# Two columns of a graph attention, computed on GpSimd and ScalarE, with another order on every engine

### What does this kernel compute?

```python
def _L0_gnn_ref(inputs, adj, Wq, bq, Wk, bk, Wv, bv, Wo, bo):
    q, k, v = (inputs @ Wq + bq), (inputs @ Wk + bk), (inputs @ Wv + bv)   # each cut into 8 heads of 32
    logits = jnp.einsum('bqhd,bkhd->bhqk', q, k) / np.sqrt(HEAD_DIM)
    logits = jnp.where(adj > 0, logits, NEG_INF)
    out = jnp.einsum('bhqk,bkhd->bqhd', softmax(logits), v).reshape(bs, n, EMBED_DIM)
    return relu(out @ Wo + bo)
def _L1_gnn_ref(graph_input, adj, W, a1, a2):
    h = jnp.einsum('bnf,of->bno', graph_input, W)
    f1 = h @ a1
    f2 = h @ a2
    e = leaky_relu(f1 + jnp.swapaxes(f2, 1, 2), negative_slope=0.2)
    attn = softmax(jnp.where(adj == 0, NEG_INF, e), axis=2)
    return elu(jnp.einsum('bnm,bmf->bnf', attn, graph_input))
x = _layernorm(x + _L0_gnn_ref(x, adj, ...))
x = _layernorm(x + _L1_gnn_ref(x, adj, ...))
```

### What was edited?

The products for `f1` and `f2` leave VectorE: GpSimd multiplies a tile of `rows` with both rows of `w12` at once (4 operations of 128x512 a batch) and ScalarE sums each half with a copy that accumulates (8 operations of 128x256 a batch). At the beginning, the first adjacency is loaded ahead of `Wv`; the weights of the later layers are loaded after the first stacks of `q` and `k`; the two fills of `k_st` are in a function of their own that runs ahead of the second `low_part`, and the fold of the weights and what takes it are in stage 0 in place of stage -1. The loops of all five engines have a new order, and stages begin at another point of it; `graph_sum` of half 0 is now called one stage earlier. The diff, cut:

```diff
+            ("den", 0, -1), ("f2", 0, -2), ("av", 1, -3), ("qk", 0, 1), ("max", 0, 0), ("qk", 1, 1),
+            ("v", 0, 1), ("pT", 0, -2), ("den", 1, -1), ("pT", 1, -2), ("pT", 2, -2), ("pT", 3, -2),
+            ("qk", 2, 1), ("wo", 0, -1), ("wo", 1, -1), ("max", 1, 0), ("qk", 3, 1), ("av", 0, -2),
+            ("v", 1, 1),
...
+            def load_rest():
+
+                weight(g_p[:, 3, :], W1, d_wrest)
...
+                sp.dma_start(bo_row, bo.rearrange("(a d) -> a d", a=1)).then_inc(d_wrest, 16)
...
                 if b == 0 and i == 1:
+                    load_rest()
                     load_next(1)
...
+            sp.dma_start(adj_in[:], adj[0].rearrange("(t p) m -> p t m", p=P)).then_inc(d_adj, 16)
             weight(g_p[:, 2, :], Wv, d_wv)
...
-            sp.dma_start(adj_in[:], adj[0].rearrange("(t p) m -> p t m", p=P)).then_inc(d_adj, 16)
...
+            def graph_product(b, t):
+
+
+                if not here(b):
+                    return
+                pool.wait_ge(x1_done, b * NT + t + 1)
+                if b == 0:
+                    pool.wait_ge(c_w12, 1)
+                else:
+                    pool.wait_ge(pT_ready, b * NT)
+                pool.tensor_tensor(g_p[:, t, :].rearrange("p (k d) -> p k d", k=2),
+                                   rows[b % 2][:, t:t + 1, :].to_broadcast([P, 2, D]), w12[:],
+                                   ALU.mult).then_inc(prod_done, 1)
...
+                graph_product(s - 3, 2); add_keys(s - 2, 3, 3); graph_product(s - 3, 3); split_xT(s)
...
+                deviation1(s - 2); add_keys(s - 1, 3, 1); graph_product(s - 2, 0); graph_product(s - 2, 1)
...
+            def graph_column(b, t, k):
+
+                if not here(b):
+                    return
+                act.wait_ge(prod_done, b * NT + t + 1)
+                if b > 0:
+                    act.wait_ge(f2_ready, b)
+                part = g_p[:, t, k * D:(k + 1) * D]
+                act.activation(part, part, ACT.Copy, accum_out=f_col[:, k, t:t + 1]).then_inc(f_done, 1)
...
+                high_part(s, 3); normalise1(s - 2, 0); normalise1(s - 2, 1); weights(s - 1, 3, 3)
+                graph_column(s - 2, 0, 0); weights(s - 1, 4, 0); graph_column(s - 2, 0, 1); weights(s - 1, 4, 1)
+                graph_column(s - 2, 1, 0); divide(s - 3, 0); weights(s - 1, 4, 2); graph_column(s - 2, 1, 1)
+                split_xT(s + 1); weights(s - 1, 4, 3); graph_column(s - 2, 2, 0); weights(s - 1, 5, 0)
+                graph_column(s - 2, 2, 1); take_v(s, 1); weights(s - 1, 5, 1); graph_column(s - 2, 3, 0)
+                graph_column(s - 2, 3, 1); weights(s - 1, 5, 2); negative(s - 3, 0); leaky(s - 2, 0)
...
-                dve.tensor_tensor_reduce(g_p[:, 0, (n % 2) * D:(n % 2 + 1) * D], rows[b % 2][:, t, :],
-                                         w12[:, n % 2, :], 1.0, 0.0, ALU.mult, ALU.add,
-                                         f_col[:, n % 2, t:t + 1]).then_inc(f_done, 1)
...
+            def clear_rows():
                 dve.memset(k_st[0][3 * HD:KR, :, :].bitcast(F32), -1.0)
                 dve.memset(k_st[1][3 * HD:KR, :, :].bitcast(F32), -1.0)
+
+                dve.wait_ge(d_wrest, 112)
+                dve.wait_ge(c_pool, 1)
+                for k in range(3):
+                    for c in range(FT):
+                        n = FT * k + c
+                        dve.tensor_scalar(spread[:, n * P:(n + 1) * P], ones[:], ab_col[:, k, c:c + 1], None,
+                                          ALU.mult).then_inc(c_spread, 1)
+
+            def take_fold():
                 dve.wait_ge(c_fold, 1)
-                dve.tensor_copy(w12[:], o_bank[0][:].rearrange("p (k d) -> p k d", k=2))
+                dve.tensor_copy(w12[:], o_bank[0][:].rearrange("p (k d) -> p k d", k=2)).then_inc(c_w12, 1)
...
+                add_mask(s - 1, 7, 3); maximum(s, 19)
+                if s == 0:
+                    take_fold()
+                maximum(s, 20); moments2(s - 3, 0); maximum(s, 21); low_part(s + 1, 1); maximum(s, 22)
...
                 if s == -1:
-                    take_fold()
-                maximum(s + 1, 0); moments1(s - 1, 0); add_mask(s, 2, 3)
+                    clear_rows()
+                low_part(s + 1, 2); maximum(s, 31); residual(s - 1, 0); moments1(s - 1, 0); residual(s - 1, 1)
+                moments1(s - 1, 1); maximum(s + 1, 0); maximum(s + 1, 1); add_mask(s, 3, 3); maximum(s + 1, 2)
+                low_part(s + 1, 3); maximum(s + 1, 3); maximum(s + 1, 4); maximum(s + 1, 5); graph_invert(s - 2)
+                mask_keys(s + 1)
...
+                scores(s - 1, 4, 2); row_scores(s, 7); scores(s - 1, 4, 3); project_v(s, 1, 1); row_scores(s, 8)
+                weigh(s - 1, 3); row_scores(s, 9); scores(s - 1, 5, 0); row_scores(s, 10); scores(s - 1, 5, 1)
+                denominators(s - 1, 0); row_scores(s, 11); scores(s - 1, 5, 2)
+                if s == 0:
                     fold()
-                row_scores(s + 1, 0); scores(s, 2, 3); project_out(s - 1, 1, 0); weigh(s, 1)
-                row_scores(s + 1, 1); project_out(s - 1, 1, 1); row_scores(s + 1, 2); turn_max(s, 1)
-                scores(s, 3, 0); row_scores(s + 1, 3); scores(s, 3, 1); project(s + 1, 3, 0); scores(s, 3, 2)
-                row_scores(s + 1, 4); scores(s, 3, 3)
+                row_scores(s, 12); scores(s - 1, 5, 3); weigh(s - 1, 4); row_scores(s, 13); spread_f2(s - 2)
+                scores(s - 1, 6, 0); row_scores(s, 14); graph_sum(s - 3, 1, 0); scores(s - 1, 6, 1)
+                row_scores(s, 15); scores(s - 1, 6, 2); graph_sum(s - 3, 1, 1); project(s + 1, 0, 0)
+                scores(s - 1, 6, 3); row_scores(s, 16); project(s + 1, 0, 1); scores(s - 1, 7, 0)
+                row_scores(s, 17); turn_max(s, 0); weigh(s - 1, 5); row_scores(s, 18); scores(s - 1, 7, 1)
+                project(s + 1, 1, 0); row_scores(s, 19); scores(s - 1, 7, 2); project_v(s + 1, 0, 0)
+                scores(s - 1, 7, 3); project(s + 1, 1, 1); row_scores(s, 20); weigh(s - 1, 6); scores(s, 0, 0)
+                row_scores(s, 21); scores(s, 0, 1); weigh(s - 1, 7); row_scores(s, 22); scores(s, 0, 2)
+                row_scores(s, 23); scores(s, 0, 3); project_v(s + 1, 0, 1); row_scores(s, 24)
+                turn_graph(s - 2, 0); scores(s, 1, 0); row_scores(s, 25); denominators(s - 1, 1); weigh(s, 0)
+                scores(s, 1, 1); turn_graph(s - 2, 1); scores(s, 1, 2); turn_graph(s - 2, 2); row_scores(s, 26)
+                scores(s, 1, 3); turn_graph(s - 2, 3); row_scores(s, 27); project(s + 1, 2, 0); scores(s, 2, 0)
+                project(s + 1, 2, 1); row_scores(s, 28); scores(s, 2, 1); row_scores(s, 29); scores(s, 2, 2)
+                project_out(s - 1, 0, 0); row_scores(s, 30); scores(s, 2, 3); project_out(s - 1, 0, 1)
+                row_scores(s, 31); weigh(s, 1); scores(s, 3, 0); project_out(s - 1, 1, 0); scores(s, 3, 1)
+                project_out(s - 1, 1, 1); row_scores(s + 1, 0); scores(s, 3, 2); row_scores(s + 1, 1)
+                turn_max(s, 1); project(s + 1, 3, 0); scores(s, 3, 3); project(s + 1, 3, 1)
+                row_scores(s + 1, 2); weigh(s, 2); row_scores(s + 1, 3); graph_sum(s - 2, 0, 0)
+                row_scores(s + 1, 4); scores(s, 4, 0); row_scores(s + 1, 5); scores(s, 4, 1)
+                project_v(s + 1, 1, 0); graph_sum(s - 2, 0, 1); row_scores(s + 1, 6)
```

More of the change, by code:

```diff
@@ L201, in _, with weight @@
         def _(sp):
+            def weight(place, src, done):
+                sp.dma_start(place.rearrange("p (c o) -> p c o", c=FT),
+                             src.rearrange("(c p) o -> p c o", p=P)).then_inc(done, 16)
+            def load_rest():
+                weight(g_p[:, 3, :], W1, d_wrest)
+                sp.dma_start(wo[:], Wo.rearrange("(c p) o -> p c o", p=P)).then_inc(d_wrest, 16)
+                sp.dma_start(ab_col[:, 0, :], a1).then_inc(d_wrest, 16)
+                sp.dma_start(ab_col[:, 1, :], a2).then_inc(d_wrest, 16)
+                for c in range(FT):
+                    sp.dma_start(ab_col[:, 2, c:c + 1], bv[c * P:(c + 1) * P].rearrange("(p a) -> p a", a=1)).then_inc(d_wrest, 16)
+                sp.dma_start(bo_row, bo.rearrange("(a d) -> a d", a=1)).then_inc(d_wrest, 16)
             def load_xT(b):
@@ L267, in stack_max @@
                                  m_parts[r * HG:(r + 1) * HG, :].bitcast(F32)).then_inc(d_mrow, 16)
+                if b == 0 and g == 1:
+                    sp.wait_ge(c_zero, 1)
+                    sp.wait_ge(c_bias, 3)
+                    for r, part in ((0, b_high), (1, b_low)):
+                        sp.dma_start(bias_rows[r:r + 1, 0, :].bitcast(F32), part.bitcast(F32)).then_inc(d_rows, 16)
             def store(b):
@@ L283, in _ @@
             sp.dma_start(bk_col[:], bk).then_inc(d_wqk, 16)
+            sp.dma_start(adj_in[:], adj[0].rearrange("(t p) m -> p t m", p=P)).then_inc(d_adj, 16)
             weight(g_p[:, 2, :], Wv, d_wv)
[L285 to L291, removed]
```

(94 more changed lines are left out.)

9 lines of the change are left out of this document (5 added, 4 removed), and 4 rows, old and new, of the table M_ORDER.

### What does the profiler show before the change?

The page is one execution under the profiler, slowest core; times in us unless marked ns, Lnnn a source line. Parts: engine busy times, 40 slices in busy tenths (PEclk is TensorE's granted clock), DMA queues, the critical chain, the costliest instruction groups (busy, mean ns, idle before and its releaser), DMA issues. The chain is left out here.

```text
span 958.0 us, 16570 instructions
## 1 busy us (share of the span) xinstructions
PE 889.6 (93%) x4716; PEld 563.7 (59%) x4716; DVE 842.7 (88%) x2183; ACT 610.7 (64%) x1201; POOL 624.4 (65%) x568
## 2 busy tenths in 40 slices
PE   4388999999999999999999999999999999999754
PEld 3254555766666665766666665766666665745343
DVE  4687898999998999999999999999999999988752
ACT  1035557576767767576767767576767767576754
POOL 1026867777685867877685867877685867868611
PEclk9589999999999999999999999999999999999997
DMA  7578775656576675556576685655576674611001
GB/s 170 114 147 134 152 149 98 120 100 132 121 146 133 114 171 92 139 106 134 119 146 133 112 172 93 140 107 131 121 145 134 113 169 74 139 18 46 14 31 44
DMA packets 68684, 111.97 MB, mean 117 GB/s; under 512 B 5617, under 2 KB 23282, under 8 KB 68594
## 3 DMA queue, kind: packets, MB, share of 16 engines
q1 hardware_dynamic: 68594, 110.91, 58.0%
HBM read 51.65 MB, written 8.39 MB: 63 GB/s over the span
## 5 line engine op out<-in xcount | busy, mean ns | idle before, releaser
L439 ACT ACTIVATE probs<-score_bank 128x512 f32<-128x512 f32 x512 | 298.2, 598 | 160.1 <-PE score_bank L866 82.6
L590 DVE CUSTOM_DVE_ANT_0 a_bank<-a_bank,mask_a 128x512 f32<-128x512 f32 x512 | 353.2, 692 | 37.4 <-PE a_bank L840 34.8
L321 POOL TENSOR_TENSOR psums<-psums,probs 128x512 f32<-128x512 f32 x256 | 341.5, 1361 | 5.1 <-ACT probs L439 5.1
L317 POOL TENSOR_TENSOR psums<-probs 128x512 f32<-128x512 f32 x128 | 188.9, 1502 | 164.0 <-PE m_bank L892 148.4
L866 PE MATMUL score_bank<-q_st,k_st 98*128 98x512 f32 x512 | 278.2, 545 | 2.2 <-ACT probs L439 2.1
L840 PE MATMUL a_bank<-k_st,q_st 96*128 96x512 f32 x512 | 227.1, 445 | 26.7 <-DVE maxes L590 17.4
L840 PEld LDWEIGHTS a_bank<-k_st,q_st 96*128 96x128 f32 x512 | 98.4, 192 | 108.8 <-DVE maxes L590 63.8
L865 PE MATMUL score_bank<-mask_t,ident_bf 128*128 128x512 bf16 x384 | 149.0, 388 | 2.9 <-ACT probs L439 2.6
L882 PE MATMUL o_bank<-probs,v 128*32 128x512 f32 x1024 | 136.9, 607 | 0.7 <-ACT probs L439 0.7
L940 PE MATMUL m_bank<-rows,g_pT 128*128 128x256 f32 x512 | 122.0, 383 | 0.8 <-ACT g_pT L489 0.8
L866 PEld LDWEIGHTS score_bank<-q_st,k_st 98*128 98x128 f32 x512 | 100.6, 196 | 31.2 <-issue 11.7
(11 more groups left out here) (98 smaller groups left out, 1388.5 us busy)
## 6 DMA issues: line engine op xcount, KB each, us to landing
adj_in<-in_adj SPq DMA_DIRECT2D x16, 1024.0 KB, 8.5
q_st<-q_h SPq DMA_DIRECT2D x64, 256.0 KB, 7.1
k_st<-k_h SPq DMA_DIRECT2D x64, 256.0 KB, 5.6
adj_in<-in_adjT SPq DMA_DIRECT2D x16, 1024.0 KB, 5.2
xT_in<-in_xT SPq DMA_DIRECT2D x16, 512.0 KB, 7.7
q_st<-q_l SPq DMA_DIRECT2D x32, 256.0 KB, 6.7
k_st<-k_l SPq DMA_DIRECT2D x32, 256.0 KB, 7.0
rows<-in_x SPq DMA_DIRECT2D x16, 512.0 KB, 3.9
```

Of the source, the lines that this page charges most:

```text
L317: pool.tensor_tensor(psums[:, j, :], probs[(u - 1) % 2][:, j, :], probs[u % 2][:, j, :], ALU.add).then_inc(add_done, 1)
L321: pool.tensor_tensor(psums[:, j, :], psums[:, j, :], probs[u % 2][:, j, :], ALU.add).then_inc(add_done, 1)
L439: act.activation(probs[u % 2][:, j, :], score_bank[c % 2][:], ACT.Exp, scale=SCALE).then_inc(exp_done, 1)
L590: dve.tensor_tensor_reduce(a_bank[n % 2][:], a_bank[n % 2][:], mask_a[b % 2][:, t, :], 1.0, -3.0e38, ALU.add, ALU.max, maxes[:, t, h:h + 1 ...
```

### How long did it take before?

| what | value |
|---|---|
| time, median of 3 runs | 961.98 us (959.82 to 962.3) |
| profiled execution: its own time, its span | 959.76 us, 958.0 us |
| TensorE busy (matmul) | 889.6 us, 93% |
| VectorE busy | 842.7 us, 88% |
| ScalarE busy | 610.7 us, 64% |
| GpSimd busy | 624.4 us, 65% |
| granted clock of TensorE, mean | 0.977 |

### What did the forecast say?

TensorE was taken to bound the repeated stage at 53.9 us. From 962 us, 6.5 for the beginning and 4.5 for fewer waits for maxima were subtracted, giving 951 us, range 938 to 962 us.

### What happened to the run time?

Slower: a run takes 3.2% more time than it did.

The changed kernel takes 994.4 us (median; 990.7 to 997.9) against 962.1 us before: 1.0325 times as long, 95% interval 1.0298 to 1.0351. The profiled execution has a span of 996.1 us, 38.1 us more than before. Each ratio is against executions of the kernel before from the same session.

The account below looks back on a forecast made before the run.

Parts of the forecast that it names:

- The bound: Repeated stage: TensorE always under way from 200 to 800 us, 53.9 us a stage; no other engine reaches that.
- VectorE's relief: Repeated stage: 8 reductions of 510 ns leave VectorE, 4.7 us with accumulator reads; it falls from 51 to about 46 us.
- the sizes of the moved work: Each stage: GpSimd gets 4 products at about 1.37 us, 5.5 us; ScalarE 8 passes at about 0.59 us, 4.7 us.
- I take 0.3 us a stage: Repeated stage: weight loads wait less for maxima, 27.7 us in 11.1 stages, mostly hidden; gain 4 to 5 us in all.
- The rival named in the prediction: Repeated stage: new work delays buffer release, TensorE switches more; 0.7 us a stage more, 967 us; slower by over 0.3%: 0.14.
- The beginning: Before the repeated stages: first maximum starts near 33 us instead of 40.4, as k_st fills move; 6 to 7 us gained.
- the drain: After the repeated stages: length holds; columns come about 2 us later, an earlier graph sum gives that back.
- the rival's second way: Repeated stage: TensorE switches more often between kinds of product, part of the rival's 0.7 us a stage; slower by over 0.3%: 0.14.

### Why was the prediction wrong?

The prediction was 951 us, 938 to 962, three in four for faster. Measured were 994.4 us, 3.25% slower. The main cause is the repeated stage: 57.2 us in place of 53.9, 36 us over 11 stages, mostly because of two places in the new orders at which TensorE stands, 1.1 us each in the mean.

- **The bound was read rightly, VectorE's relief was not.** TensorE was under way without a gap from 200 to 800 us, VectorE, GpSimd and ScalarE were not full, and the sizes of the moved work were near: products 1.53 us (1.37 forecast), column passes 0.42 us and 0.2 for the accumulator (0.59 forecast). But VectorE was to fall from 51 to about 46 us a stage, and by its 521.5 us in that stretch it is still busy 49.7. Its share fell from 95% to 87% mostly because the stage grew. Three kinds of its operations grew in the mean from 400 to 800 us: the last step of the elu from 0.68 to 1.23 us, the row mask from 1.52 to 2.33, the key mask from 1.22 to 1.73. The first step of the elu fell from 1.13 to 0.68.
- **The step that failed** is "I take 0.3 us a stage" of gain: it took the sum of work per engine for the question and put the effect of the new orders at nothing, without walking through them. With TensorE saturated and fed by engines that take their calls in a fixed order, the question was which call stands in front of which. In place of a gain of 0.3 us each stage grew by 3.3.
- **One call among the DMA issues is the first part.** In the new order the load of `rows`, which waits for an elu late in the stage, stands before the copies of k into `k_st`. In one steady stage k's data was ready at 608.3 us and its copy issued at 613.0; ScalarE then waited 3.6 us for its landing before it could write the next `k_h`, and TensorE stood 1.5 us for the bank behind it. With the two calls exchanged and nothing else the kernel took 979.1 us, the stage 55.8.
- **The second part is a mask in the wrong place.** The row mask took 2.33 us and an elu 1.77 in one block between two maxima, because GpSimd ran seven key sums in a row beside them; with GpSimd idle they take 1.22 and 0.68. TensorE stood 1.1 us. The kernel before had both operations beside a run of eleven key sums, but apart (0.68 and 1.52 us), and TensorE did not stand; so it is the block together with the run that costs. Moving the elu behind the maximum gained nothing (999.0 us alone, 980.0 with the stack moved), since it, or its first step, still waited in that run. Moving the mask to just before the run, besides the stack, brought it to 1.24 us, the stage to 54.5 us and TensorE's idle time to none; the kernel took 973.9 us, for its early stages were 6 us slower with the mask there. How long an operation of VectorE was held up followed the operation of GpSimd beside it: up to 1.2 us beside key sums of 1.28, and 1.6 us (a reduction of 2.06 us in place of 0.42) beside one of 2.38 us. This is as the Trainium skill has it, "SBUF — State Buffer", in the section "SBUF: two separate sides": VectorE and GpSimd take one pair of ports as an exclusive lock for a whole instruction, for VectorE where it runs in a two-port mode or has two SBUF inputs (the latter only against a GpSimd operation that reads SBUF). The trace agrees: the maxima, with one input from PSUM, kept their 0.69 us under the same key sums. Not every operation with two SBUF inputs was held up, though: in the same run the first step of an elu took 0.68 us.
- **The rival named in the prediction had the right sign, but not the main mechanism.** It gave 0.7 us a stage by the new work between exponentials and key sums and by more switches of TensorE between kinds of product, and 967 us. With only the columns put back on VectorE, in the new orders, both of TensorE's waits were still there, so the moved work did not make them; that kernel took 1063.6 us and the stage 62.7: there the reductions stood beside GpSimd's work (up to 2.06 us each), TensorE had two more waits, 2.9 us together, and its granted clock fell to 0.57 for 4 us. With only the columns moved, in the old orders, it took 1041.3 us, because `f2` came 3.2 us too late for TensorE's old place for it. In these placements the move alone and the orders alone each cost more than both together; the two misplaced calls of the new orders made most of the loss.
- **The beginning was right, and the drain was not.** The first maximum came at 32.6 us in place of 40.4 (forecast: near 33). By batch 4 the two kernels were level again, 229.2 against 229.6 us, but TensorE had then made 28 matmuls more (977 against 949), about 5 us of work at 294 a stage of 53.9 us, an estimate. Of the 7.4 us, 4.4 went between batches 1 and 2, with 16 of these matmuls. It is the new orders and not the moved columns that do this: that step took 48.2 us with the columns put back on VectorE, and 43.9 with only the columns moved, as before. The drain, said to hold its length, had 28 matmuls less to make and yet took 2.5 us more, at a granted clock of 0.88 against 0.95; no run tells which call is at fault there.

The stage went from 57.17 us to 55.84 with the k copies ahead, to 54.52 with the mask moved as well, against 53.90 before: of the 3.3 us, 1.3 are shown for the copies and 1.3 for the mask, and 0.6 stay open. In that remainder TensorE is always under way. It changes from the other products to float32 ones 23 times a stage and not 20. That is the rival's second way, and the size is near its 0.7 us, but no run isolates it.

### What carries over to other kernels?

Where one engine is saturated and all engines run fixed orders, taking 9% off a neighbour need not be worth anything: here the gain was nothing. Walk the new order of every queue, the DMA issues too, and ask of each call what it waits for and which ready call stands behind it. Do not put several operations of VectorE between SBUF tiles beside a run of GpSimd work where the saturated engine waits for the result behind them. A gain at the beginning counts only if it is still there at the end, so compare milestones per batch and in the drain, and count the work done up to each, since a new order also moves work across them.

### What did the runs show of the hardware that was not expected?

- One wait of TensorE of 3.2 us was followed by a granted clock of 0.57 in the next 4 us, between stretches at 1.00, and the pace of its matmuls went from 0.23 us to 0.43. Waits of 0.7 to 1.7 us in the changed kernel, at least 18 us apart, left the clock at 1.00 from 200 to 800 us. With the columns back on VectorE no wait of the stage shown was over 2 us, but one of 0.98 and one of 1.92 us ended within 3 us of each other, and the clock was again 0.57, from 566 to 570 us.
- A copy with an accumulated sum of 128x256 on ScalarE takes 0.42 us and 0.2 us for reading the accumulator, and two in a row start 0.40 us apart: the reading hides behind the next one.
- VectorE's added time under GpSimd's key sums is up to 1.2 us for one operation, not a share of its length: 0.68 us became 1.77 or 1.85, 1.22 us became 2.33. Beside GpSimd's split of 2.38 us a reduction went from 0.42 to 2.06. GpSimd's seven key sums took 10.7 us in place of the 9.0 that seven of 1.28 make.
